# Expert results added into a token table by accumulating indirect DMAs, in place of result rows gathered at the end

### What does this kernel compute?

```python
x = x + moe(adaptive_ffn(x, cond))          # first layer
x = x + bit_ffn(low_rank(x, cond))          # second layer

def moe(x):                                 # T = 2048 tokens, top 2 of 8
    gates = softmax(x @ Wg); idx1, idx2 = the two best experts
    w1, w2 = gate1 / denom, gate2 / denom
    # each expert's queue of tokens: pos1, pos2, cut at C
    h  = gelu(einsum('ecd,edf->ecf', xe, W1) + b1)
    ye = einsum('ecf,efd->ecd', h, W2) + b2
    return ye[idx1, pos1] * w1 * keep1 + ye[idx2, pos2] * w2 * keep2

def low_rank(x, mu):                        # K = 30
    U = (mu @ W_dec + b_dec).reshape(B, 257, 30); param = U @ V
    return x @ param[:, :-1] + param[:, -1]

def bit_ffn(x):                             # 8-bit tokens, ternary weights
    h = silu(depthwise_conv1d(bit_linear(x, w1)))
    return bit_linear(h, w2)
```

### What does the change do?

`y_rows` and the gathers behind the loop are gone. A DRAM table `x2_rows` starts as a copy of x. Row order in `h_rows` and the new tables is by partition. GpSimd gathers with each tile the tokens' shares of all experts (`share_rows`), picks this expert's column, ScalarE scales b2 by it, VectorE's eviction takes the weight as its scale, and GpSimd adds the result into `x2_rows` by an indirect DMA with `compute_op=add`. Empty slots point to spare rows. Adds run one after the other. Behind the last one SyncE loads `x_sb` from the table in eight DMAs. The first tile is turned ahead of the wait for the plan, and the shares are computed behind its evacuation.

```diff
+            sp.dma_start(x2_rows[T:T + 4 * P, :].rearrange("(p i) d -> p i d", p=P), x_sb[:, 0:4, :]).then_inc(x_rows_out, 16)
+            sp.dma_start(x2_by_tile, x_sb[:, :, :]).then_inc(x_rows_out, 16)
+            sp.dma_start(share_rows[T:T + P, :], x_sb[:, 0, 0:2 * E]).then_inc(shares_out, 16)
...
+            sp.wait_ge(shares_made, 2)
+            sp.dma_start(share_by_tile, shares.rearrange("p i s e -> p i (s e)")).then_inc(shares_out, 16)
...
-                                    sp.dma_start(y_rows[bass.ds(row, P), :], y_sb[v]).then_inc(result_out[v], 16)
-                                    sp.sem_inc(blank_out, 16)
-                                with sp.Else():
-                                    sp.dma_start(y_rows[bass.ds(row, P), :], x_sb[:, 0, :]).then_inc(blank_out, 16)
+                                    sp.sem_inc(results_seen, 1)
...
+            sp.wait_ge(results_all_added, 1)
+            for s in range(STEPS):
+                sp.dma_start(x_sb[:, PAIR * s:PAIR * (s + 1), :], x2_by_tile[:, PAIR * s:PAIR * (s + 1), :]).then_inc(x2_in[s], 16)
...
+            pool.wait_ge(constants_made, 9)
+            pool.wait_ge(x_rows_out, 32)
+            for k in range(4):
+                pool.indirect_dma_start(out=x2_rows, out_offset=bass.IndirectOffsetOnAxis(ap=spare_rows[:, k:k + 1].bitcast(U32), axis=0),
+                                        in_=x_sb[:, k, :], in_offset=None, compute_op=ALU.add).then_inc(result_added[k % 2], 16)
+
+            def gather_shares(v):
+                pool.wait_ge(shares_out, 32)
+                pool.indirect_dma_start(out=shares_now[:, v, :, :].rearrange("p s e -> p (s e)"), out_offset=None, in_=share_rows,
+                                        in_offset=bass.IndirectOffsetOnAxis(ap=row_now[:, v:v + 1].bitcast(U32), axis=0)
+                                        ).then_inc(shares_gathered[v], 16)
+
+            def save_row(v, m):
+                pool.wait_ge(result_added[v], pool.snap(16 * m + 16))
+                pool.sem_inc(row_free, 1)
+                pool.tensor_copy(row_of_result[:, v:v + 1], row_now[:, v:v + 1]).then_inc(row_saved[v], 1)
+                pool.wait_ge(row_saved[v], m)
+
+            def add_result(v, m, others_added):
+
+                pool.wait_ge(result_done[v], pool.snap(m + 1))
+                pool.wait_ge(result_added[1 - v], others_added)
+                pool.sem_inc(rows_free, 1)
+                pool.wait_ge(x_rows_out, 32)
+                pool.indirect_dma_start(out=x2_rows, out_offset=bass.IndirectOffsetOnAxis(ap=row_of_result[:, v:v + 1].bitcast(U32), axis=0),
+                                        in_=y_sb[v], in_offset=None, compute_op=ALU.add).then_inc(result_added[v], 16)
+
+            def pick_weight(v, m, e):
+                pool.wait_ge(shares_out, 32)
+                pool.wait_ge(shares_gathered[v], pool.snap(16 * m + 16))
+                pool.wait_ge(result_done[v], pool.snap(m + 1))
+                pool.tensor_copy(weight_now[:, v, :].unsqueeze(2), shares_now[:, v, :, bass.ds(e, 1)]).then_inc(weight_picked[v], 1)
...
-                        with pool.If(n_tiles > half_j * 2):
-                            with pool.If(n + half_j > 0):
-                                gather(e * TE + half_j * 2, 0, base[0] + half_j)
-                        with pool.If(n_tiles > half_j * 2 + 1):
-                            gather(e * TE + half_j * 2 + 1, 1, base[1] + half_j)
+                        for v in range(2):
+                            with pool.If(n_tiles > half_j * 2 + v):
+                                m = pool.snap(base[v] + half_j)
+                                k = e * TE + half_j * 2 + v
+                                with pool.If(m > 0):
+                                    save_row(v, m)
+                                    gather(k, v, m)
+                                    gather_shares(v)
+                                    others = pool.snap(base[1 - v] + half_j)
+                                    add_result(v, m, pool.snap(16 * others + (16 if v == 0 else 32)))
+                                with pool.Else():
...
+                                pick_weight(v, m, e)
...
+            save_row(0, count[0])
+            add_result(0, count[0], pool.snap(16 * count[1] + 16))
...
-            for s in range(STEPS):
-                if s >= RING:
-                    pool.wait_ge(x2_done, PAIR * (s - RING + 1))
-                for t in range(PAIR):
-                    for c in range(2):
-                        pool.indirect_dma_start(out=yg[:, s % RING, t, c, :], out_offset=None, in_=y_rows,
-                                                in_offset=bass.IndirectOffsetOnAxis(ap=slot[:, c, PAIR * s + t:PAIR * s + t + 1].bitcast(U32), axis=0)
-                                                ).then_inc(results_gathered[s % RING], 16)
...
+                                    act.wait_ge(b2_in[u], 16 * (pair + 1))
+                                    act.wait_ge(result_done[v], m + 1)
+                                    act.wait_ge(weight_picked[v], m + 1)
+                                    act.activation(b2_weighted[v], b2_now[:, u, :], ACT.Copy, scale=weight_now[:, v, 1:2]).then_inc(b2_weighted_done[v], 1)
...
-                                    dve.wait_ge(b2_in[u], 16 * (pair + 1))
-                                    dve.wait_ge(result_out[v], m * 16 + 16)
+                                    dve.wait_ge(b2_weighted_done[v], m + 1)
+                                    dve.wait_ge(result_added[v], m * 16 + 32)
                                     dve.wait_ge(result_summed[v], m + 1)
-                                    dve.scalar_tensor_tensor(out=y_sb[v], in0=ps[:, 4 + v, 0:D], scalar=1.0 / W_SCALE, in1=b2_now[:, u, :],
+                                    dve.scalar_tensor_tensor(out=y_sb[v], in0=ps[:, 4 + v, 0:D], scalar=weight_now[:, v, 0:1], in1=b2_weighted[v],
                                                              op0=ALU.mult, op1=ALU.add).then_inc(result_done[v], 1)
...
-            def combine(s):
-                dve.wait_ge(results_gathered[s % RING], 16 * 2 * PAIR * (s // RING + 1))
...
-                pe.wait_ge(x2_done, PAIR * (s + 1))
+                pe.wait_ge(x2_in[s], 16)
```

More of the change, by code:

```diff
@@ L70, in moe_bitnet_program @@
     out_tok = out.rearrange("b (n p) d -> p (b n) d", p=P)
-    h_rows = nc.dram_tensor("h_rows", [T, 2 * D], F16, kind="Internal").ap()
-    y_rows = nc.dram_tensor("y_rows", [NS * P, D], F32, kind="Internal").ap()
+    h_rows = nc.dram_tensor("h_rows", [T + P, 2 * D], F16, kind="Internal").ap()
+    x2_rows = nc.dram_tensor("x2_rows", [T + 4 * P, D], F32, kind="Internal").ap()
+    share_rows = nc.dram_tensor("share_rows", [T + P, 2 * E], F32, kind="Internal").ap()
+    h_by_tile, x2_by_tile, share_by_tile = (rows[0:T, :].rearrange("(p i) d -> p i d", p=P) for rows in (h_rows, x2_rows, share_rows))
     u_rows = nc.dram_tensor("u_rows", [B, D * K], F32, kind="Internal").ap()
@@ L93, in moe_bitnet_program @@
         rank = sb("rank", [P, E], F32)
-        token_id = sb("token_id", [P, 2, NT], F32)
+        row_number = sb("row_number", [P, 2, NT], F32)
+        spare_row = sb("spare_row", [P, 1], F32)
+        spare_rows = sb("spare_rows", [P, 4], I32)
         cond_sb = sb("cond_sb", [B, P], F32)
@@ L152, in moe_bitnet_program @@
         slot = sb("slot", [P, 2, NT], I32)
+        empty = sb("empty", [P, NS], F32)
         slot_hi = sb("slot_hi", [P, 2, NT], I32)
@@ L179, in moe_bitnet_program @@
         plan = sb("plan", [1, E + 1, FIELDS], I32)
-        n_taken = sb("n_taken", [1, 1], I32)
         none_next = sb("none_next", [1, E], F32)
-        token_now = sb("token_now", [P, 2], I32)
+        row_now = sb("row_now", [P, 2], I32)
+        row_of_result = sb("row_of_result", [P, 2], I32)
+        shares_now = sb("shares_now", [P, 2, 2, E], F32)
+        weight_now = sb("weight_now", [P, 2, 2], F32)
         w_area = sb("w_area", [P, 8 * WN], F32)
@@ L215, in moe_bitnet_program @@
         y_sb = [carve(D, F32) for _ in range(2)]
+        b2_weighted = [carve(D, F32) for _ in range(2)]
         hot_lo = a[:, 0:NT * P].bitcast(F16).rearrange("p (c i l) -> p c i l", c=2, i=NT)
@@ L251, in moe_bitnet_program @@
         peak = sb("peak", [P, 2, S], F32)
+        shares = peak[:, 0, 0:2 * NT * E].rearrange("p (i s e) -> p i s e", s=2, e=E)
+        share_one = peak[:, 1, 0:NT * E].rearrange("p (i e) -> p i e", e=E)
         magnitude = [peak[:, 1, :], hT[:, :, :, :].rearrange("p a c t -> p (a c t)")]
@@ L330, in moe_bitnet_program @@
         result_done = [sem(f"result_done{n}") for n in range(2)]
-        result_out = [sem(f"result_out{n}") for n in range(2)]
-        blank_out = sem("blank_out")
-        y_rows_done = sem("y_rows_done")
+        result_added = [sem(f"result_added{n}") for n in range(2)]
+        row_saved = [sem(f"row_saved{n}") for n in range(2)]
+        shares_made = sem("shares_made")
+        shares_out = sem("shares_out")
```

(101 more changed lines are left out.)

21 lines of the change are left out of this document (removed).

### Where does the old version spend its time?

The page is one execution under the profiler, slowest core; times in us unless marked ns, Lnnn a source line. Parts: engine busy times, 40 slices in busy tenths (PEclk is TensorE's granted clock), DMA queues, the critical chain, the costliest instruction groups (busy, mean ns, idle before and its releaser), DMA issues.

```text
span 445.7 us, 10485 instructions
## 1 busy us (share of the span) xinstructions
PE 344.5 (77%) x3231; PEld 264.5 (59%) x3232; DVE 288.7 (65%) x664; ACT 222.5 (50%) x452; POOL 113.8 (26%) x145
## 2 busy tenths in 40 slices
PE   4999962399999999899999997065879761864535
PEld 4367741288988998799889997033544320533424
DVE  2231199656775677567756565546784899789675
ACT  3242373345553565455534444414653998795143
POOL 1042270222222222122222210677810000441000
PEclk9985556589999999999999999558766996888668
DMA  7961205234343144321117110133310000012032
GB/s 210 414 219 47 72 25 194 70 111 141 135 141 132 58 141 135 132 62 47 47 49 234 47 35 24 53 100 96 94 35 1 0 1 0 18 55 72 24 118 94
DMA packets 31001, 41.06 MB, mean 92 GB/s; under 512 B 6087, under 2 KB 26503, under 8 KB 30855
## 3 DMA queue, kind: packets, MB, share of 16 engines
q1 hardware_dynamic: 26758, 30.34, 20.3%
q0 software_dynamic: 4224, 10.49, 7.7%
HBM read 26.08 MB, written 12.64 MB: 87 GB/s over the span
## 4 chain that ended last, share of the span: by engine, by line
PE 57%; DVE 17%; issue 10%; POOL 8%; ACT 3%; DMA 3%; SPq 1%; POOLq 0%; DVEq 0%; ACTq 0%
PE ps L1434 19%; PE ps L1450 19%; POOL w_area L625 8%; PE ps L1320 3%; DVE peak L1210 3%; PE ps L1335 2%; PE ps L1549 2%; PE ps L1517 2%; PE ps L1329 2%; PE ps L1312 2%; DVE early L1200 2%; PE ps L1405 2%; DVE wdec L1200 1%; DVE x_sb L1237 1%; DVE early L1229 1%
## 5 line engine op out<-in xcount | busy, mean ns | idle before, releaser
L736 ACT ACTIVATE early<-ps,b_now 128x128 f32<-128x128 f32 x256 | 80.0, 364 | 101.4 <-PE ps L1434 97.2
L1434 PE MATMUL ps<-early,w_area 128*128 128x128 f16 x1536 | 93.2, 222 | 5.8 <-issue 5.0
L1434 PEld LDWEIGHTS ps<-early,w_area 128*128 128x128 f16 x1536 | 89.2, 99 | 10.6 <-issue 9.3
L1450 PE MATMUL ps<-w_area,early 128*128 128x256 f16 x768 | 90.1, 273 | 0.1
L1450 PEld LDWEIGHTS ps<-w_area,early 128*128 128x128 f16 x768 | 72.9, 98 | 10.1 <-DVE early L1091 1.8
L1091 DVE TENSOR_TENSOR early<-early 128x256 f16<-128x256 f32 x128 | 54.6, 426 | 4.4
L1089 DVE CAST early<-early 128x256 f16<-128x256 f32 x128 | 37.3, 291 | 26.7 <-ACT early L736 25.9
L1517 PE MATMUL ps<-h_tok,w1qT 128*128 128x512 f16 x128 | 33.7, 416 | 19.8 <-DVE early L1202 13.7
L625 POOL DMA_INDIRECT w_area<-y_rows,slot x32 | 35.6, 1114 | 30.4 <-POOLq L618 20.9
L586 POOL COPY token_now<-slot_token 128x1 int32 (+1 forms) x32 | 9.5, 296 | 125.7 <-PE ps L1405 107.6
L589 POOL DMA_INDIRECT early<-h_rows,token_now x32 | 33.2, 1037 | 24.3 <-POOL token_now L586 24.3
(11 more groups left out here) (220 smaller groups left out, 541.8 us busy)
## 6 DMA issues: line engine op xcount, KB each, us to landing
w_area<-in_L_ffn_W_dram SPq DMA_DIRECT2D x8, 1024.0 KB, 5.6
y_rows<-early SPq DMA_DIRECT2D x32, 128.0 KB, 1.7
y_rows<-x_sb SPq DMA_DIRECT2D x4, 1024.0 KB
wdec<-in_L_cond_W_dec_dram SPq DMA_DIRECT2D x1, 3855.0 KB, 17.5
x_sb<-in_x_dram SPq DMA_DIRECT2D x4, 512.0 KB, 5.6
h_rows<-h_cut SPq DMA_DIRECT2D x4, 512.0 KB, 2.9
wdec<-in_L_ffn_w_dram SPq DMA_DIRECT2D x2, 1024.0 KB, 6.7
h_cut<-early POOLq DMA_DIRECT2D x8, 256.0 KB, 2.2
```

Of the source, the lines that this page charges most:

```text
L736: ins = act.activation(g32[v][:, f * P:(f + 1) * P], hidden(f), ACT.Gelu, bias=b1_now[:, u, f:f + 1], scale=1.0 / W_SCALE)
L1434: ins = pe.matmul(dst, w[u][:, c * F + f * P:c * F + (f + 1) * P], xgT[v][:, (part_x * DC + c) * P:(part_x * DC + c + 1) * P], start=(m == ...
L1450: ins = pe.matmul(ps[:, 4 + v, 0:D], g[v][:, f * P:(f + 1) * P], w[u][:, WN + f * D:WN + (f + 1) * D], start=(f == 0 and m == 0), stop=(f ...
```

### How fast was the old version?

| what | value |
|---|---|
| median of 3 runs | 446.12 us |
| profiled execution, its own time | 447.18 us |
| its span in the trace | 445.7 us |
| TensorE (PE) busy | 344.5 us, 77% |
| VectorE (DVE) busy | 288.7 us, 65% |
| ScalarE (ACT) busy | 222.5 us, 50% |
| GpSimd (POOL) busy | 113.8 us, 26% |
| PE busy in the loop, 96 to 276 us | 174.81 of 180.00 us, granted clock 1.00 |
| PE busy from 292 to 343 us | 40.40 of 51.00 us, granted clock 0.69 |

### What was expected?

It took TensorE's 5.7 us per tile as the loop's bound, just exceeded by GpSimd's new round of about 5.95 us. Loop losses of 17 us and gains behind it of 10 us gave 446.1 + 17 - 10, about 453 us, range 431 to 473.

### What happened to the run time?

New time over old: 1.023, so slower.

The changed kernel took 457.33 us (median of 4 runs, 453.79 to 461.49), against 445.9 us before. The ratio is 1.023, with a 95% interval of 1.0149 to 1.031. It is slower beyond the noise, by 1.5 to 3.1%. The profiled execution was the longest of its four, 461.49 us, and the ratio leaves it out as more than 1.5% slower than the fastest. They lie 14.3 us apart where the medians lie 11.4 us apart, so a few microseconds of the stage differences may belong to this one execution.

A forecast was written before the change was run, and what follows sets the result against it.

The forecast's parts named there:

- The main cause: Expert loop: GpSimd's new work per tile takes about 5.95 us, just above TensorE's 5.7 us, so GpSimd paces the loop.
- The sum of the round: GpSimd's work per tile: copies 3 x 0.3, indirect DMAs 3 x 1.0, issue, waits and register work, given as about 5.95 us.
- The loss in the loop: Whole loop: 8 us over 31 tiles, 7 us at expert borders, 2 us for later first shares; 17 us added.
- The expert borders: In the loop: reading the plan at seven expert borders costs about 1 us each past the slack, 7 us more.
- The start of the loop: First tiles: their shares come later, which costs 2 us.
- The gain behind the loop: After the loop: 32 gathers go; first evacuation 4.3 us sooner after the ternary weights, shorter steps 6 us; 10 us saved.
- steps of 4.9 us: Behind the loop: eight steps, before every 5.8 us, come every 4.9 us without gathers and two VectorE sums; 6 us saved.
- half clock: Steps behind the loop: the 4.9 us estimate has VectorE, ScalarE and a half-clocked TensorE working in turn.

### Why was the prediction right, and where its terms were not?

**The main cause: right.** It said that GpSimd's new work per tile would exceed the 5.7 us in which TensorE does a tile, and that the loop would lose more than the end gains. The kernel went from 445.9 to 457.33 us. GpSimd's round, which was one row gather, became a row gather, a share gather, an accumulating scatter and three small copies, and took 6.1 to 6.5 us in the middle of the loop without a wait for another engine. With the share gathers of all but the first tiles left out the kernel took 436.48 us. With a share gather more per tile it took 494.45 us. One indirect DMA of about 1.27 us per tile is thus worth 21 us less or 37 us more. It is less in one direction because below 5.7 us TensorE is the bound again. The round is not issue alone: the copy of the weights also waits for the share gather to land, for about 0.2 us in most rounds and for some 2.5 us in three of them. The adding is not the main cause: with writes in place of adds, in the same order, the kernel still took 453.72 us.

**The sum of the round: added wrongly, and its terms right only together.** For a round it had copies of 0.9 us, three indirect DMAs with their issue 3.6, and waits and register work 1.75, and called that 5.95 us. These make 6.25 us. Measured were 6.27 us on average over four rounds in a row. In a round of 6.07 us the three DMAs took 3.89 us from start to start and the rest 2.18 us, so one term was too small and the other too large. The wait of the weight copy for the landed shares is inside the 3.89 us and was no term of the prediction. With 6.25 the loss is 0.55 us x 31 = 17 us and not 8 us, and the forecast would have been 462 us, about as far above the measured time as 453 us is below it.

**The loss in the loop: mis-sized, 17 us in all against 32.** From the third tile's W2 matmuls on, the loop lost 24.6 us, where the prediction had 8 for rounds and 7 for expert borders. The rounds' steady length stands for about 17 us of it (0.58 us x 30). Three rounds of 9.12, 9.01 and 9.03 us hold some 8 us more than the average of 6.27. In them a share gather took 4.8 to 5.6 us to land, where the median is 2.4, next to a 1 MB weight load, and GpSimd stood before the weight copy. The prediction had no such term.

**The expert borders: the step failed.** It charged 7 us for seven borders. SyncE loads eight weight matrices of 1 MB, two for each expert that has tokens, so four experts work and there are three borders. The rounds there took 6.87, 7.47 and 7.26 us, together 2.8 us over the average. TensorE had paused at the borders before the change too, for 1.07, 1.72 and 1.06 us, so the new rounds there added next to nothing. That the late landings came to about the 7 us charged here is luck.

**The start of the loop: mis-sized, 2 us against about 8.** The first tiles' shares are stored and gathered again before GpSimd may go on. The weight copy waited 2.63 us for them, and it started 97.31 - 92.48 = 4.83 us after their gather, which had gone out 0.3 us behind a 1 MB weight load. The third tile's row gather went out at 101.00 us instead of 94.74, and TensorE stood for 5.78 us and then ran 24 matmuls in 4.67 us at a granted clock of 0.57, which take 2.8 us at 1.00. The start lost 6.4 us and began 1.4 us later. Without any share gather TensorE's wait was gone and the kernel took 431.34 us, 5.1 us less than with the first ones kept. The Trainium skill, page "DMA: Bandwidth & Descriptors", section on the anatomy of one DMA on the GpSimd path, says that about 2 us of such a DMA are fixed and mostly the wait for completion. In the middle this trace agrees: a share gather of 128 rows of 64 bytes had a median of 2.4 us to landing, and the row gathers before, 128 rows of 1 KB, had 2.8 us. Beside the weight loads in the loop it was 4.75 to 5.57 us.

**The gain behind the loop: right in kind, mis-sized, 10 us against 18.** It expected ScalarE's first evacuation to come 4.3 us sooner, gated by the ternary weights, with the last add and the reload of x hidden behind them. They were not quite hidden: the weights ended at 320.56 us, and the evacuation began at 321.55 behind transposes that had waited 8.42 us for the reload. The gap from the loop to the second layer shrank by 3.5 us. It expected steps of 4.9 us; they took (351.07 - 321.55) / 7 = 4.2 us, against 5.8 before. In all the eight steps took 37.0 us instead of 51.7. The gathers, VectorE's two sums per step and part of TensorE's slowness went together: the granted clock in this stage was 0.85 instead of 0.69. The estimate had kept TensorE at half clock. Their shares were not separated. With results stored by SyncE and no adds, the kernel took 439.88 us and kept this gain.

The two errors, 15 us too little loss and 8 us too little gain, partly cancel: the forecast was 453 us, the measured median 457.33 us. The direction came from the right mechanism; that the number came so near is in part luck.

### What carries over to other kernels?

An engine with slack has a budget of one period of the bound: list what it does per tile, start to start, add it up carefully, and compare. If an item in its queue needs what an earlier one fetches, the landing belongs in the sum, and so does its worst case beside a large load. Moving work from the end of a kernel into its loop pays only while every helper engine's round stays below the bound's. And look at the first tiles of the loop by themselves, since new inputs that they wait for hold up the queue for those behind.

### What did the runs show of the hardware?

- A GpSimd span is not what its instruction costs in the queue. In the kernel without later share gathers the adding scatter shows a span of 1.60 us (median), yet the next copy starts 1.03 us after it. And with 0.64 us less span per scatter the kernel changed by 3.6 us and not by 20. The Trainium skill, page "Perfetto Trace Analysis", section "GPSIMD Engine Instruction", advises to time such instructions by the spacing of their starts and not by the reported duration. These runs agree, with one caution: with share gathers the spacing was 1.31 us behind an adding scatter and 1.29 us behind a plain one, and there it holds the next copy's wait for another transfer.
- The adding itself is nearly free in this kernel: 457.33 us against 453.72 us with plain writes, where 32 scatters of 128 rows of 1 KB run. Past the sixth scatter the rounds with adds are no longer than those with plain writes. An adding scatter does take longer to land, a median of 3.8 us (in the kernel without later share gathers) against 2.5 us for the plain one; a round is longer than either, and in the changed kernel the profile has one scatter waiting for the add before it, the last, for 2.6 us.
- The landing of a small gather varies. The share gathers, 8 KB each, took 2.4 us to land (median), and 5.57, 4.75 and 5.15 us when a 1 MB load went out within 0.8 us of them.
- A TensorE that had idled came back slower. After 5.78 us without work 24 matmuls took 4.67 us at a granted clock of 0.57, where they took 2.91 us at 1.00 without that gap.
